# A gated cross-attention block: the order of TensorE, VectorE and ScalarE within a half laid anew

**Trace summary.** One profiled execution on the slowest core, in us unless ns is written; L12 is line 12 of the kernel. 1 busy time (PEld: TensorE's weight loads), 2 busy tenths in 40 slices (PEclk: granted clock), 3 DMA queues, 4 the chain that ended last, 5 costly groups with the idle time before them and its releaser, 6 DMA issues. The chain is left out here.

```text
span 386.8 us, 6501 instructions
## 1 busy us (share of the span) xinstructions
PE 324.0 (84%) x2406; PEld 161.4 (42%) x2406; DVE 265.4 (69%) x511; ACT 182.8 (47%) x352; POOL 177.9 (46%) x153
## 2 busy tenths in 40 slices
PE   0986568678888889888898899889999999999983
PEld 0643122222433334333344233435564655655652
DVE  3856564865777866778676667359898788784661
ACT  1354034644565575655664467155445343353440
POOL 6288654464687676876646426213413413220000
PEclk9999755986999999999996799999999999999998
DMA  7568563163352736346361030003041240531111
GB/s 212 157 204 192 121 155 107 37 158 84 84 146 50 175 100 173 90 131 131 86 179 42 2 59 0 2 0 58 0 110 55 55 108 3 108 90 20 55 56 58
DMA packets 60642, 35.32 MB, mean 91 GB/s; under 512 B 35832, under 2 KB 59816, under 8 KB 60608
## 3 DMA queue, kind: packets, MB, share of 16 engines
q1 hardware_dynamic: 59840, 34.46, 35.5%
q0 software_dynamic: 208, 0.15, 0.5%
q10 hardware_dynamic: 560, 0.26, 0.3%
HBM read 15.85 MB, written 11.60 MB: 71 GB/s over the span
## 5 line engine op out<-in xcount | busy, mean ns | idle before, releaser
L804 DVE TENSOR_REDUCE neg_max<-mx 128x4 f32<-128x616 f32 x128 | 95.5, 788 | 53.2 <-PE mx L916 53.2
L627 ACT ACTIVATE probs<-st_bank 128x512 f32<-128x512 f32 x160 | 88.6, 597 | 56.9 <-PE st_bank L958 54.6
L916 PE MATMUL mx<-k_stack,q_stack 49*128 49x154 f16 x512 | 56.0, 244 | 19.0 <-DVE neg_max L804 11.0
L1442 DVE SCALAR_TENSOR_TENSOR n_hidden<-n_up_bank,n_silu 128x512 f32<-128x512 f32 x48 | 32.6, 681 | 28.5 <-PE n_up_bank L1469 24.6
L1393 ACT ACTIVATE n_silu<-n_gate_bank 128x512 f32<-128x512 f32 x48 | 28.0, 595 | 50.8 <-PE n_gate_bank L1469 50.8
L1469 PE MATMUL n_gate_bank<-xt,w_gu 128*128 128x512 f16 x192 | 49.3, 379 | 1.8 <-PEq L339 1.8
L958 PE MATMUL st_bank<-q_stack,k_stack 50*128 50x512 f16 x128 | 39.7, 406 | 12.9 <-ACT probs L627 12.5
L1469 PE MATMUL n_up_bank<-xt,w_gu 128*128 128x512 f16 x192 | 49.3, 379 | 0.0
L916 PEld LDWEIGHTS mx<-k_stack,q_stack 49*128 49x128 f16 x512 | 25.9, 98 | 36.0 <-DVE neg_max L804 17.3
L1425 DVE TENSOR_TENSOR n_h_lo<-n_hidden,n_h_hi 128x512 f16<-128x512 f32 x48 | 38.9, 810 | 0.8
L549 POOL TENSOR_TENSOR att<-tp,inv 128x512 f32<-128x512 f32 x16 | 16.9, 1057 | 45.1 <-DVE inv L822 45.1
(11 more groups left out here) (131 smaller groups left out, 459.4 us busy)
## 6 DMA issues: line engine op xcount, KB each, us to landing
q_stack<-q_scratch SPq DMA_DIRECT2D x32, 192.0 KB, 3.4
x_sb<-in_x_dram SPq DMA_DIRECT2D x8, 512.0 KB, 4.8
q_scratch<-q_hi SPq DMA_DIRECT2D x32, 128.0 KB
out_dram<-x_sb SPq DMA_DIRECT2D x7, 512.0 KB, 3.3
q_scratch<-q_lo SPq DMA_DIRECT2D x16, 128.0 KB
k_stack<-k_scratch SPq DMA_DIRECT2D x4, 240.0 KB, 4.1
wi_gu<-in_w_gate_t_dram SPq DMA_DIRECT2D x1, 768.0 KB, 4.2
wi_gu<-in_w_up_t_dram SPq DMA_DIRECT2D x1, 768.0 KB, 4.5
```

Source lines behind the costliest of these rows:

```text
L627: act.activation(probs[:, k, :], st_bank[k % 2][:, :], ACT.Exp, scale=EXP_SCALE).then_inc(exp_done, 1)
L804: dve.tensor_reduce(neg_max[:, t, :, UNIT_PAIRS * w:UNIT_PAIRS * (w + 1), tile], mx[v % 2][:, :, 0:UNIT_PAIRS * KEYS].rearrange("q r (a k) ...
L916: last = pe.matmul(mx[v % 2][:, r, KEYS * a:KEYS * a + KEYS], q_stack[rows, parity, p, P * tile:P * tile + P], k_stack[rows, p, b, 0:KEYS] ...
L1442: dve.scalar_tensor_tensor(hidden[:, h % 2, :], up_bank[use % FFN_BANKS][:, :], HIDDEN_SCALE * WEIGHT_SCALE / X_SCALE, silu[:, use % FFN_B ...
```

**Old kernel.**

| | us |
|---|---|
| median of 3 runs | 386.96 (386.6 to 387.12) |
| the profiled execution, its own time | 388.55 |
| its span | 386.8 |
| TensorE busy | 324.0 (84%) |
| VectorE busy | 265.4 (69%) |
| ScalarE busy | 182.8 (47%) |
| GpSimd busy | 177.9 (46%) |

**Reference program.**

```python
def reference(x, ctx, mask, ...):
    # attention, 16 heads of 16
    q = layernorm(x) @ W_Q + b_Q ; k = ctx @ W_K + b_K ; v = ctx @ W_V + b_V
    sim = einsum("bhqd,bhkd->bhqk", q, k) / 4.0
    sim = where(mask, finfo.min, sim)
    att = einsum("bhqk,bhkd->bhqd", softmax(sim), v)
    x = x + tanh(g_xattn) * (att @ W_O + b_O)
    # feed-forward, integer weights times 1/127
    h = silu(layernorm(x) @ wg.T) * (layernorm(x) @ wu.T)
    return x + tanh(g_ffn) * (h @ wd.T)
```

**Change tried.** The lists of three engines for a half are laid out in another order. On TensorE the eight maxima units stand one at a time between scores, query projection and output projection; the output projection is cut into its four matmuls, and both pieces of the values stand at the end. VectorE takes the row statistics at the start of a half and spreads turning and inversion between pairs of reductions. ScalarE copies the high query part after step 5 and the full one after step 7, and scales the maxima before step 9. The loads of `x` are issued one chunk earlier, and the statistics wait for the previous chunk's to be done.

```diff
@@ sync
             load_x(4)
             stack_max(0, 1)
+            load_x(5)
...
-                    if c + 4 < CHUNKS:
-                        load_x(c + 4)
+                    if c + 5 < CHUNKS:
+                        load_x(c + 5)
@@ scalar
                     for k in range(STEPS):
+                        if k == 9 and c + 1 < CHUNKS:
+                            max_scale(c + 1, t)
                         exp_step(half, k)
-                        if k == 4 and c + 2 < CHUNKS:
+                        if k == 5 and c + 2 < CHUNKS:
                             q_copy(c + 2, t)
+                        if k == 7 and c + 2 < CHUNKS:
                             q_full(c + 2, t)
                         if k == 7 and half >= OUT_LAG:
                             o_copy(half - OUT_LAG)
-                        if k == 9 and c + 1 < CHUNKS:
-                            max_scale(c + 1, t)
@@ vector
-                    for j in range(STEPS // 2):
-                        if j == 1 and half:
-                            turn(half - 1, 0)
-                            turn(half - 1, 1)
-                            invert(half - 1)
-                        for v in MAX_UNITS[j] if c + 1 < CHUNKS else ():
-                            max_unit(c + 1, t, v)
-                        if j == 0 and half and (half + 1) // DT < CHUNKS:
-                            max_rows((half + 1) // DT, (half + 1) % DT)
-                        if j in (2, 3) and c + 4 < PREPARED:
-                            rows_stats(c + 4, [2 * t + j - 2])
-                        if j == 4 and half:
-                            turn_back(half - 1)
-                        if j == 4 and t == 1 and c + 4 < PREPARED:
-                            stats_end(c + 4)
...
+                    if half and (half + 1) // DT < CHUNKS:
+                        max_rows((half + 1) // DT, (half + 1) % DT)
+                    if c + 4 < PREPARED:
+                        rows_stats(c + 4, [2 * t, 2 * t + 1])
+                    max_units(c + 1, t, 0)
+                    if half:
+                        turn(half - 1, 0)
+                        turn(half - 1, 1)
+                    max_units(c + 1, t, 2)
+                    if half:
+                        invert(half - 1)
+                    max_units(c + 1, t, 4)
...
+                    if t == 1 and c + 4 < PREPARED:
+                        stats_end(c + 4)
+                    max_units(c + 1, t, 6)
+                    if half:
+                        turn_back(half - 1)
@@ tensor
-                    for j in range(STEPS // 2):
-                        scores_and_maxima(c, t, j, MAX_UNITS[j] if c + 1 < CHUNKS else ())
-                        if j == 0 and half:
-                            rest_values(half - 1)
-                        if j in (1, 2) and c + 2 < CHUNKS:
...
-                            q_project(c + 2, t, [j - 1])
-                        if j in (2, 3) and half >= OUT_LAG:
...
-                            out_project(i // 2, i % 2, acc[1], [j - 2])
-                        if j == 4:
...
-                            values(half, 0)
...
-                            values(half, 1)
...
+                    max_unit(c + 1, t, 0)
+                    scores(c, t, 0)
+                    scores(c, t, 1)
+                    max_unit(c + 1, t, 1)
+                    if half:
+                        rest_values(half - 1)
...
+                    scores_around(c, t, 2, 2)
+                    queries(c, t, 0)
+                    max_unit(c + 1, t, 3)
+                    scores(c, t, 4)
+                    scores(c, t, 5)
+                    queries(c, t, 1)
+                    max_unit(c + 1, t, 4)
+                    scores(c, t, 6)
+                    max_unit(c + 1, t, 5)
+                    out_of(half, 0, 0)
+                    scores(c, t, 7)
+                    out_of(half, 0, 1)
+                    max_unit(c + 1, t, 6)
+                    out_of(half, 1, 0)
+                    out_of(half, 1, 1)
+                    max_unit(c + 1, t, 7)
+                    scores(c, t, 8)
+                    scores(c, t, 9)
+                    first_values(c, t)
+                    second_values(c, t)
```

More of the change, by code:

```diff
@@ L74 @@
 FFN_BANKS = 3
-MAX_UNITS = ((0, 1), (2,), (3, 4), (5, 6), (7,))
 OUT_LAG = 3
@@ L711, in rows_stats @@
                     dve.wait_ge(x1_done, 2 * (n - CHUNKS + 1))
+                if n:
+                    dve.wait_ge(stats_done, n)
                 for t in tiles:
@@ L837, in residual, with max_units @@
                                   ALU.add).then_inc(x1_last, 1)
+            def max_units(n, t, first_unit):
+                if n < CHUNKS:
+                    max_unit(n, t, first_unit)
+                    max_unit(n, t, first_unit + 1)
             for t in range(DT):
@@ new lines, in _ @@
+                    max_units(c + 1, t, 4)
+                    if half == HALVES - 2:
+                        dve.wait_ge(weights_loaded, 48)
+                        dve.tensor_reduce(w_top[:, 0:1], wi_gu[:].rearrange("p t w n -> p (t w n)"), AX.X,
+                                          ALU.max, apply_absolute_value=True)
+                        dve.tensor_reduce(w_top[:, 1:2], wi_d[:].rearrange("p t n -> p (t n)"), AX.X,
+                                          ALU.max, apply_absolute_value=True).then_inc(wide_found, 1)
+                        dve.wait_ge(wide_found, 1)
+                        dve.tensor_scalar(w_wide[:], w_top[:], NARROW_MAX, None, ALU.is_gt).then_inc(wide_found, 1)
@@ new lines, in _ @@
+                    if half == HALVES - 1:
+                        dve.wait_ge(wide_counted, 1)
+                        dve.tensor_reduce(w_count[:], mx[1][0:1, 1, 0:2], AX.X, ALU.max).then_inc(narrow_set, 1)
+                        dve.wait_ge(narrow_set, 1)
+                        dve.tensor_scalar(narrow_flag[:], w_count[:], 0.0, None, ALU.is_equal).then_inc(narrow_set, 1)
+                    if t == 1 and c + 4 < PREPARED:
+                        stats_end(c + 4)
+                    max_units(c + 1, t, 6)
@@ L907, in q_project, with max_part @@
                     last.then_inc(q_psum, 1)
-            def max_half(n, t, v, r, pairs=range(UNIT_PAIRS)):
-                b, parity = n // PER_BATCH, n % 2
+            def max_part(n, t, v, r, a):
                 tile, w = divmod(v, HALF_PAIRS // UNIT_PAIRS)
                 rows = slice(HEAD_ROWS * r, HEAD_ROWS * r + MAX_ROW)
[L914 to L919, removed]
+                p = HALF_PAIRS * t + UNIT_PAIRS * w + a
+                return pe.matmul(mx[v % 2][:, r, KEYS * a:KEYS * a + KEYS],
+                                 q_stack[rows, n % 2, p, P * tile:P * tile + P],
+                                 k_stack[rows, p, n // PER_BATCH, 0:KEYS], start=True, stop=True)
             def max_free(n, t, v):
@@ L928, in max_unit @@
             def max_unit(n, t, v):
+                if n == CHUNKS:
+                    return
                 max_free(n, t, v)
@@ L932, in max_unit, with scores_around @@
                     for r in range(2):
-                        last = max_half(n, t, v, r, [a])
+                        last = max_part(n, t, v, r, a)
                 last.then_inc(mx_psum, 1)
[L936 to L946, removed]
+            def scores_around(c, t, k, v):
+                scores(c, t, k)
+                if c + 1 < CHUNKS:
+                    max_free(c + 1, t, v)
+                    for a in range(UNIT_PAIRS):
+                        max_part(c + 1, t, v, 1, a)
+                scores(c, t, k + 1)
+                if c + 1 < CHUNKS:
+                    for a in range(UNIT_PAIRS):
+                        last = max_part(c + 1, t, v, 0, a)
+                    last.then_inc(mx_psum, 1)
             def scores(c, t, k):
@@ L984, in rest_values, with out_part @@
                 last.then_inc(pv_psum, 1)
-            def out_project(c, u, dst, tiles=range(2)):
-                for i in tiles:
-                    q0 = P * (2 * u + i)
-                    for k in range(DT):
[L990 to L993, removed]
+            def out_part(i, dst, tile, k):
+                c, u = divmod(i, DT)
+                q0 = P * (2 * u + tile)
+                last = pe.matmul(dst[:, DIM * tile:DIM * tile + DIM], att_t[:, c % 2, k, q0:q0 + P], wo[:, k, :],
+                                 start=(k == 0), stop=(k == DT - 1))
+                if tile == 1 and k == DT - 1:
+                    last.then_inc(o_psum, 1)
@@ new lines, in out_project, with out_of @@
+            def out_project(i, dst):
+                for tile in range(2):
+                    for k in range(DT):
+                        out_part(i, dst, tile, k)
+            def out_of(half, tile, k):
+                i = half - OUT_LAG
+                if i < 0:
+                    return
+                if tile == 0 and k == 0:
+                    pe.wait_ge(pv_turned, GROUPS * half)
```

(59 more changed lines are left out.)

**Effect.** New time over old: 1.0295, so slower.

The changed kernel took 397.55 us (median of 4 runs, 395.54 to 401.29), the kernel before 386.78 us on the same chip. The ratio is 1.0295, with a 95% interval of 1.0216 to 1.0374: about 3% slower. The profiled execution took 397.47 us, its span was 395.5 us.

The account below looks back on a forecast made before the run. TensorE's fixed order was taken to bound each half: 1.7 us less, partly given back by a late transposed load in every second half, net 0.7 us over some 14 halves, 10 us in all. Forecast 377 us, range 368 to 388.

Parts of the forecast that it names:

- The order bounds a half: Attention stage, 16 halves: TensorE's fixed order sets a steady half's 12.0 us; the new order closes at about 10.3 us.
- The 0.91, 0.28 and 0.66 us gaps: TensorE's idle times in a steady half, for the turned accumulator, a row maximum and an exponential: 1.85 us in all.
- The transposed load becomes late: DMA queue: behind the later low query part's bounce, the load lands 1 to 2 us late in every second half.
- Net gain: Attention halves: the shorter order less the late load's price leaves 0.7 us a half over some 14 halves, 10 us.
- The last chunk gains nothing: Last chunk of the attention stage: it has no maxima, so the new order was to save 0 us there.
- The way to the other side: Maxima scaling before exponential 9 needs all eight reductions; if VectorE runs late, 393 us; chance of slower 0.18.

**Why the prediction was wrong.**

The main cause: the new order made TensorE wait about 2.0 us for the transposed load in every second half (3.2 and 3.5 us in two cases), and in four of five cases the granted clock had fallen from 2.4 to 1.2 GHz when it went on. Between 94 and 207 us its mean was 0.88 of full speed, against 1.00 before the change. With only that load moved ahead in the DMA queue, and the changed order on all engines, the kernel took 374.3 us, faster than the 385.1 us of the kernel before beside it; with the load no earlier but the idle time partly filled with useless matmuls, it took 383.6 us and the clock stayed at 1.00 there.

For nine steady halves the parts can be told apart, by differences between traces of one execution each. The sizes of the last two rows are rough:

| nine halves | us | step |
|---|---|---|
| the kernel before | 107.9 | |
| new order, load early: no wait, full clock | 95.7 | -12.3 by the order |
| new order, load late, wait filled: full clock | 103.8 | +8.1 by the late load |
| the changed kernel: load late, clock falls | 113.3 | +9.5 by the low clock |

With the wait filled, the load landed about 1 us later in three halves than in the changed kernel, so the third row charges it too much. Worked out from the changed kernel's own halves, with the one that waited 2.01 us at the upper clock (12.01 us) as the measure, I estimate 6.3 us for the load and 11.3 us for the clock. The order's gain was real, and the load and the clock took back 17.6 us for the 12.3 it brought. Of the 8.7 us between the two spans these nine halves are 5.4 us and the four behind them 3.2 us.

- **The order bounds a half, and the new one closes at about 10.3 us, 1.7 us less: right in the main.** A half without a wait for the load took 10.54 us, 1.5 us less than the 12.0 before. The 0.91, 0.28 and 0.66 us gaps became one of 0.56 us.
- **The transposed load becomes late by 1 to 2 us in every second half: right in size, but not for the reason given.** A half with a wait of 2.0 us was 1.5 us longer than one without (12.01 against 10.54 us); two of five waits were longer, 3.2 and 3.5 us. The prediction blamed the full query copy's place behind step 7. GpSimd, which makes the low query part that goes through memory ahead of the load, never waited for that copy in the halves in question; it waited for the inversion, which stands behind two more reductions and put the low part back by 0.95 us. With the inversion and the full copy both back in their old places the wait was 0.7 us in three cases of four, and the kernel took 378.5 us.
- **Net gain 0.7 us a half, 10 us in all: this is the step that failed.** At full clock the net was good: 12.01 and 10.54 us are on average 0.7 us less than 12.0. That it came out so well is partly luck, since the order's gain was 0.2 us too large in it and the load's price 0.5 us too large. But every duration in the sum was taken from rows at the upper clock, and what a wait does to the clock was put at nothing. The wait cost its own length and then, in four of five cases, slower matmuls behind it: one such half took 16.45 us, of which about 4.4 us are the low clock; the estimate for nine halves is 11.3 us. The kernel before had shown both levels itself: its clock line had 0.5 early on and 0.6 and 0.7 at about 210 us, where the halves took 13 to 15 us in place of 12. The prediction did not ask what TensorE had done ahead of them. There it had waited 1.53 us for an exponential, where a steady half waits 0.66 us, and the values' 16 matmuls behind took 3.38 us where the upper clock needs 1.92:

```profile
74.41 0.39 PE L958 MATMUL st_bank<-q_stack,k_stack 50*128 50x512 f16 x1 [1.53 <-ACT probs L627]
...
76.53 3.38 PE L972 MATMUL acc<-probs,v_full 128*32 128x512 f32 x16
```

The page "TensorE: Matmul & The Clock Gate" of the Trainium skill, section "HAM oscillation — how this bites in real kernels", describes a kernel in which a wait for data of about 3 to 5 us before each group of matmuls brings the clock down every time. This trace agrees in part: slow projections stand right behind four of the five waits (1.97, 2.04, 3.23 and 3.47 us), two of which are shorter than that, and behind the fifth, of 2.01 us, the clock had not fallen.
- **The last chunk gains nothing: it lost 4.0 us.** Its two halves took 10.03 and 9.82 us against 8.03 and 7.82. Without maxima and query projections, five scores in a row follow each other at the pace of the exponentials, with waits of 0.47 and 0.20 us. Behind them the clock was at its lower level for about 3 us, and six output matmuls took 2.93 us. With the load moved ahead and two output matmuls put back between those scores the halves were 8.03 and 7.82 us again, but the two halves before them grew by 6 us at the lower clock, so the sum did not fall. That the scores brought the clock down is therefore not shown, and what decides where the slow stretch falls at this end is open: the last four halves took between 39.6 and 47.7 us in the traces.
- **The way to the other side, exponential 9 held up by the maxima scaling, 393 us: its time came near, its mechanism did not occur.** ScalarE's scaling had no wait of its own in front of it in the steady halves; none of the lost time stands there.
- **Not in the prediction: the statistics now stand in front of a half's reductions.** In the first half VectorE waited 7.52 us there for a load of `x` issued at about 54 us, and held TensorE up for 6.67 us. The first remainder came 2.4 us later than before, but the third came 0.4 us earlier, so by then it was made good.

**What to carry to other kernels.**

A wait on TensorE has two prices: its own length, and the matmuls behind it if the clock falls. The second can be the larger: here an estimated 11.3 us against 6.3. So before an order is tightened, list the loads whose landing has little slack (here 1.3 us) and ask what moves their issue later while the point of use moves earlier. A load that depends on nothing late should not stand behind one that does in the same queue: moving one issue here turned a loss of 3% into a gain of 3%.

**What the runs showed of the hardware.**

Across the traces TensorE waited 11 times for 1.8 to 3.5 us for the transposed load; behind 8 of these waits its matmuls ran at the lower clock, behind 3 (2.01, 1.98 and 2.16 us) they did not. With such waits in every second half the mean clock was 0.88 over 113 us; the kernel before, with gaps of 0.91, 0.66 and 0.28 us in each half and more idle time in total (18.4 against 12.1 us), held 1.00 over the same stretch. The executions of the changed kernel differ with the clock granted: 395.54 us at a mean of 0.902 over the span, 401.29 us at 0.892. Useless matmuls in a wait paid for themselves: 383.6 us with them, 397.6 us without. The same transposed load, issued at the same place in the half, took 4.6 us to its use in some halves and 5.5 to 5.9 us in others; what it shared the engines with was not followed up.
